# Cross-attention and expert FFN: the first slots' rows turned around the last batch's value product, and the last batches' side work reordered

**Profile.** The page is one execution under the profiler, slowest core; times in us unless marked ns, Lnnn a source line. Parts: engine busy times, 40 slices in busy tenths (PEclk is TensorE's granted clock), DMA queues, the critical chain, the costliest instruction groups (busy, mean ns, idle before and its releaser), DMA issues.

```text
span 302.1 us, 8446 instructions
## 1 busy us (share of the span) xinstructions
PE 284.9 (94%) x3021; PEld 218.0 (72%) x3021; DVE 179.8 (60%) x423; ACT 139.0 (46%) x295; POOL 146.4 (48%) x397
## 2 busy tenths in 40 slices
PE   6899999999999999997789899999999999999992
PEld 5777777787878788865689789558498565576771
DVE  2456888878787778897758621453371255660720
ACT  1466655566555666552534307144533343335240
POOL 5788677776777675586704571222222211111012
PEclk9999999999999999999999999999999999999999
DMA  5995345455551011136324979988599688775000
GB/s 152 322 342 185 102 133 166 150 159 173 174 176 40 36 38 37 37 99 248 109 75 153 338 242 380 406 328 311 189 352 399 215 310 294 273 273 191 18 20 17
DMA packets 29961, 57.88 MB, mean 192 GB/s; under 512 B 2909, under 2 KB 18399, under 8 KB 29792
## 3 DMA queue, kind: packets, MB, share of 16 engines
q1 hardware_dynamic: 26624, 50.34, 48.0%
q0 software_dynamic: 2304, 6.82, 7.1%
q10 hardware_dynamic: 992, 0.17, 0.4%
HBM read 51.04 MB, written 6.55 MB: 191 GB/s over the span
## 4 chain that ended last, share of the span: by engine, by line
PE 74%; DVE 15%; POOL 4%; DMA 2%; issue 2%; POOLq 0%; ACT 0%; DVEq 0%; ACTq 0%
PE scores_all L1450 11%; PE scores_all L1447 9%; PE bank L1408 7%; DVE peaks L773 7%; PE scores_all L1420 6%; PE scores_all L1150 5%; PE bank L1285 5%; PE bank L1278 4%; PE scores_all L1254 4%; PE bank L1420 4%; PE scores_all L1408 3%; PE bank L1235 3%; PE bank L1210 3%; PE bank L1169 2%; PE bank L1219 2%
## 5 line engine op out<-in xcount | busy, mean ns | idle before, releaser
L497 POOL DMA_INDIRECT out<-y_sb,scatter_i x18 | 18.3, 1015 | 92.7 <-DVE y_sb L1101 91.8
L773 DVE TENSOR_REDUCE peaks<-scores_all 128x16 f32<-128x2048 f32 x16 | 36.6, 2289 | 1.4 <-PE scores_all L1150 1.3
L1450 PE MATMUL scores_all<-w_sb,hT 128*128 x160 | 36.8, 383 | 0.5 <-issue 0.5
L595 ACT ACTIVATE shared<-scores_all 128x2048 f32<-128x2048 f32 x16 | 30.1, 1878 | 12.5 <-PE scores_all L1254 12.5
L1450 PEld LDWEIGHTS scores_all<-w_sb,hT 128*128 128x128 f32 x160 | 29.6, 190 | 8.0 <-issue 4.4
L1101 DVE TENSOR_TENSOR y_sb<-inputs,scores_all 128x256 f32<-128x256 f32 x18 | 7.6, 420 | 42.0 <-issue 23.0
L654 ACT ACTIVATE hT<-hT 128x512 f32<-128x512 f32 x16 | 10.1, 630 | 42.2 <-DVE hT L1079 42.0
L577 ACT ACTIVATE shared<-bank,bk_pair,own 128x128 f32<-128x128 f32 x64 | 24.1, 457 | 10.3 <-PE bank L1210 10.3
L503 POOL DMA_INDIRECT inputs<-records,gather_i x18 | 17.8, 990 | 9.7 <-issue 4.6
L632 ACT ACTIVATE hT<-bank,b_sb 128x128 f32<-128x128 f32 x48 | 13.5, 372 | 13.7 <-PE bank L1408 13.5
L590 ACT COPY shared<-bank 128x256 f32<-128x256 f32 x16 | 6.0, 374 | 29.6 <-PE bank L1244 29.6
(11 more groups left out here) (255 smaller groups left out, 650.1 us busy)
## 6 DMA issues: line engine op xcount, KB each, us to landing
w_own<-in_w SPq DMA_DIRECT2D x18, 1024.0 KB, 7.0
shared<-in_w SPq DMA_DIRECT2D x12, 1024.0 KB, 7.5
w_sb<-in_w SPq DMA_DIRECT2D x8, 1024.0 KB, 6.0
records<-record SPq DMA_DIRECT2D x16, 256.0 KB, 2.3
inputs<-in_x SPq DMA_DIRECT2D x3, 512.0 KB, 7.7
inputs<-in_ctxT SPq DMA_DIRECT2D x3, 512.0 KB, 7.3
b_sb<-in_b SPq DMA_DIRECT2D x1, 1024.0 KB, 9.1
inputs<-records,gather_i POOLq DMA_INDIRECT x18, 4.7
```

The source lines that it names most:

```text
L595: ins = a.activation(probsT.rearrange("p j h k -> p (j h k)"), scores_all[:], ACT.Exp, scale=SCALE)
L773: ins = v.tensor_reduce(spots, scores_all[:].rearrange("p (j c i k) -> p j c i k", j=STRIPS, c=KC, k=P), AX_X, ALU.max)
L1450: ins = t.matmul(Y_BANK[s % 2][:, 0:D], hT[:, s % 2, c], w2_flat[:, bass.ds(e * (FC * D) + c * D, D)], start=(c == 0), stop=(c == FC - 1))
```

**Timings so far.**

| what | before |
|---|---|
| time, median of three runs | 305.37 us (302.83 to 305.51) |
| the profiled execution: its own time | 303.96 us |
| the profiled execution: span | 302.1 us |
| TensorE busy | 284.9 us (94%) |
| VectorE / ScalarE / GpSimd busy | 60% / 46% / 48% |
| TensorE in the chain that ended last | 74% |
| VectorE in the same chain | 15% |
| granted TensorE clock | 9 tenths or more in every slice (mean 0.998) |

**Task.**

```python
def reference(x, ctx, ...):                     # x, ctx: 16 x 128 x 256, float32
    x = x + xattn(layernorm(x), ctx)
    return x + ffn(layernorm(x))

def xattn(q_in, ctx):                           # 16 heads of 16
    Q, K, V = q_in @ Wq.T + bq, ctx @ Wk.T + bk, ctx @ Wv.T + bv     # split into heads
    p = softmax(einsum('bhqd,bhkd->bhqk', Q, K) / sqrt(16))
    return merge_heads(einsum('bhqk,bhkd->bhqd', p, V)) @ Wo.T + bo

def ffn(x):                                     # 8 experts, 256 -> 1024 -> 256
    expert_id = argmax(x @ wr + br)             # one expert a token
    y = gelu(x @ w1[e] + b1[e]) @ w2[e] + b2[e] # for every expert e
    return y of expert_id
```

**Patch.** There are seven edits. (1) TensorE turns the rows of slot 0 before the value product of batch 15, and those of slot 1 after it; the turn of batch 13's normalized rows moves between two halves of slot 0's first up product. (2) Batch 14's output projection goes to K's PSUM bank (`O_BANK`), so that the value product of batch 15 waits for the first transpose of batch 14's weighed values (`turned_done`) and no longer for its residual (`x1_done`); route(13), which writes K's bank, waits for that residual. (3) ScalarE copies slot 0's rows before it loads the Gelu table and slot 1's after it, and batch 13's rows after both. (4) On VectorE the choice of the early tokens moves behind batch 13's residual and statistics. (5) `keep_used` is cut in two: `keep_places` and the ids come after `weigh(15)`, the rest after the last normalization. (6) GpSimd's bias addition of batch b waits until VectorE has divided batch b-1's values. (7) The load of the fifth block of up weights (n = 4) waits for slot 3's gather, which before was waited for by the sixth.

```diff
--- before.py
+++ after.py
@@ -202,6 +202,7 @@
         scores_all = psum("scores_all", [P, STRIPS * 512])
         banks = [scores_all[:, 512 * j:512 * (j + 1)] for j in range(STRIPS)] + [psum(f"bank{i}", [P, 512]) for i in range(4, 8)]
         S_BANK, U_BANK, K_BANK, M_BANK, V_BANK = banks[0:4], banks[4], banks[5], banks[6], banks[7]
+        O_BANK = (U_BANK, K_BANK)
         H_BANK, Y_BANK = (banks[0:2], banks[4:6]), banks[2:4]
 
         w2_flat = w2_sb[:].rearrange("p e c d -> p (e c d)")
@@ -340,9 +341,10 @@
                 for n in range(EARLY, BLOCKS):
                     if n == EARLY:
                         sp.wait_ge(sm["slots_done"], 2)
+                    if n == EARLY + 1:
+                        sp.wait_ge(gathered_in[EARLY], 16)
                     if n == first_load[first_split]:
                         sp.wait_ge(sm["slots_done"], 3)
-                        sp.wait_ge(gathered_in[EARLY], 16)
                     load_up_weights(n)
             for i in range(Y_RING):
                 sp.wait_ge(y_out[i], 16 * ((SLOTS - 1 - i) // Y_RING + 1))
@@ -440,6 +442,7 @@
                 if b == 0:
                     pool.wait_ge(sm["bo_done"], 1)
                 pool.wait_ge(sm["xn_done"], b + 1)
+                wait_for(pool, "weighed_done", b)
                 g.tensor_tensor(x_all[:, b], x_all[:, b], bo_all[:], ALU.add).then_inc(sm["xb_done"], 1)
 
             pool.wait_ge(sm["consts_pool"], 2)
@@ -687,10 +690,10 @@
                 if live(b - 2) and b < NB - 1:
                     take_x2T(b - 2)
 
+            take_xe(0)
             a.activation(warm[:], minus_half[:], ACT.Gelu)
+            take_xe(1)
             take_x2T(NB - 3)
-            take_xe(0)
-            take_xe(1)
             take_logits(NB - 3)
             take_x2T(NB - 2)
             act.wait_ge(sm["bias_in"], 16 * 3)
@@ -800,7 +803,7 @@
                 dve.wait_ge(sm["xb_done"], b + 1)
                 if b >= RECORDS:
                     dve.wait_ge(record_out[b % RECORDS], b // RECORDS * 16)
-                v.tensor_tensor(record[:, b % RECORDS, 0:D], U_BANK[:, 0:D], x_all[:, b], ALU.add).then_inc(sm["x1_done"], 1)
+                v.tensor_tensor(record[:, b % RECORDS, 0:D], O_BANK[b == NB - 2][:, 0:D], x_all[:, b], ALU.add).then_inc(sm["x1_done"], 1)
 
             stats_x(0)
             masks()
@@ -865,15 +868,17 @@
                 v.tensor_tensor(chosen[:], hit[:], tok1[:, 0:FIRST].unsqueeze(2).broadcast_to(by_slot), ALU.mult)\
                     .then_inc(sm["chosen_done"], 1)
 
+            def keep_places():
+                dve.wait_ge(sm["chosen_done"], 1)
+                v.tensor_scalar(low_i[:, 0:FIRST], rank_i[:, 0:FIRST], UNIT - 1, None, ALU.bitwise_and)
+                link(v.tensor_scalar(unit_i[:, 0:FIRST], rank_i[:, 0:FIRST], UNIT.bit_length() - 1, None, ALU.logical_shift_right))
+                v.tensor_copy(low[:, 0:FIRST], low_i[:, 0:FIRST])
+                link(v.tensor_copy(unit[:, 0:FIRST], unit_i[:, 0:FIRST]))
+
             def keep_used():
-                dve.wait_ge(sm["chosen_done"], 1)
                 link(v.tensor_scalar(early_ends[:, PAD:], ends[:, 3, PAD:], float(UNITS), float(UNITS * EARLY), ALU.mult, ALU.min))
                 link(v.tensor_tensor(less[:, 0], early_ends[:, PAD:], early_ends[:, PAD - 1:PAD + E - 1], ALU.subtract))
                 v.tensor_scalar(full_base[:], less[:, 0], -1.0, float(UNITS * EARLY), ALU.mult, ALU.add)
-                v.tensor_scalar(low_i[:, 0:FIRST], rank_i[:, 0:FIRST], UNIT - 1, None, ALU.bitwise_and)
-                link(v.tensor_scalar(unit_i[:, 0:FIRST], rank_i[:, 0:FIRST], UNIT.bit_length() - 1, None, ALU.logical_shift_right))
-                v.tensor_copy(low[:, 0:FIRST], low_i[:, 0:FIRST])
-                v.tensor_copy(unit[:, 0:FIRST], unit_i[:, 0:FIRST])
                 link(v.tensor_tensor(early_part[:], onehot[:, 0:FIRST], less[:, 0:1].broadcast_to([P, FIRST, E]), ALU.mult))
                 link(v.tensor_reduce(early_units[:], early_part[:], AX_X, ALU.add))
                 link(v.tensor_tensor(early_flag[:], unit[:, 0:FIRST], early_units[:], ALU.is_lt))
@@ -1022,13 +1027,14 @@
                     find_early_places()
                 if b == FIRST + 4:
                     place_early_rows(FIRST // 2, FIRST)
-                    choose_early_tokens()
                 if live(b - 1):
                     residual(b - 1)
                     stats_x1(b - 1)
-            keep_used()
+                if b == FIRST + 4:
+                    choose_early_tokens()
+            weigh(NB - 1)
+            keep_places()
             spread_ids(0)
-            weigh(NB - 1)
             residual(NB - 1)
             stats_x1(NB - 1)
 
@@ -1048,6 +1054,7 @@
 
             normalize_last()
 
+            keep_used()
             keep_low()
 
             with nc.vector.register("dve_0") as r0, nc.vector.register("dve_1") as r1, \
@@ -1158,7 +1165,10 @@
             def weigh_values(b):
                 pe.wait_ge(sm["exp_done"], b + 1)
                 pe.wait_ge(sm["v_taken"], b + 1)
-                wait_for(pe, "x1_done", b)
+                if b == NB - 1:
+                    pe.wait_ge(sm["turned_done"], NB - 1)
+                else:
+                    wait_for(pe, "x1_done", b)
                 if b == 0:
                     pe.wait_ge(sm["bo_done"], 1)
                     pe.wait_ge(sm["consts_pool"], 4)
@@ -1193,6 +1203,8 @@
                 wait_for(pe, "q_taken", b + 5)
                 wait_for(pe, "k_taken", b + 4)
                 wait_for(pe, "logits_taken", b)
+                if b == NB - 3:
+                    pe.wait_ge(sm["x1_done"], NB - 1)
                 if b == 0:
                     pe.wait_ge(sm["wr_in"], 16)
                 bank = (V_BANK if b < NB - 3 else K_BANK if b < NB - 1 else M_BANK)[:, D:D + E]
@@ -1281,8 +1293,10 @@
 
             def project_o(b):
                 pe.wait_ge(sm["o_done"], b + 1)
+                if b == NB - 2:
+                    pe.wait_ge(sm["k_taken"], NB)
                 for c in range(KC):
-                    ins = t.matmul(U_BANK[:, 0:D], oT[:, c], wo_sb[:, c], start=(c == 0), stop=(c == KC - 1))
+                    ins = t.matmul(O_BANK[b == NB - 2][:, 0:D], oT[:, c], wo_sb[:, c], start=(c == 0), stop=(c == KC - 1))
                 ins.then_inc(sm["y_ready"], 1)
 
             def project_bv():
@@ -1376,14 +1390,12 @@
                 if live(b - 1):
                     project_o(b - 1)
 
-            weigh_values(NB - 1)
-            turn_x1(NB - 3)
-
             def turn_xe(s):
                 pe.wait_ge(gathered_in[s], 16)
                 if s == 0:
                     pe.wait_ge(sm["v_taken"], NB)
                     pe.wait_ge(sm["ids_taken"], 1)
+                    pe.wait_ge(sm["logits_taken"], NB - 3)
                 if s > 0:
                     pe.wait_ge(sm["xeT_taken"], s)
                 for c in range(KC):
@@ -1455,8 +1467,11 @@
                 pe.wait_ge(sm["w2_in"], 16 * E)
                 pe.wait_ge(sm["slots_done"], 1)
                 turn_xe(0)
+                weigh_values(NB - 1)
                 turn_xe(1)
-                up(0, 0, 4)
+                up(0, 0, 2)
+                turn_x1(NB - 3)
+                up(0, 2, 4)
                 project_o(NB - 1)
                 route(NB - 3)
                 turn_x1(NB - 2)
```

**After the run.** Faster: a run takes 0.95% less time than it did.

| what | before | after |
|---|---|---|
| time, median of 20 runs each | 303.69 us (302.01 to 307.49) | 301.00 us (299.42 to 302.92) |
| the profiled execution: its own time, its span | 303.96 us, 302.1 us | 301.09 us, 299.2 us |
| ratio of the times | | 0.9905, 95% interval 0.9884 to 0.9925 |

The change takes 0.95% off (0.75% to 1.16%), about 2.9 us. All ratios here leave out the slow executions, those more than 1.5% above the fastest of their kernel, so they differ a little from the quotient of two medians. The kernel before, known from three runs as 305.37 us, came to 303.69 us over twenty, so the forecast of 303.1 us (301.3 to 305.2) was too high, though its difference of 2.3 us lay near the measured one.

The account below looks back on a forecast made before the run. The prediction took TensorE, busy for 94% of the span, to bound the kernel. Its terms summed as 2.1 - 0.2 + 0.4 = 2.3 us saved, giving 303.1 us, with a range of 301.3 to 305.2 us.

Parts of the forecast that it names:

- difference of 2.3 us: Whole kernel: 2.1 us from the end of attention, less 0.2 us for later bookkeeping, plus 0.4 us from slot 3's gather.
- the bias delay: GpSimd's bias addition in each batch: its delay touches GpSimd and VectorE only, where TensorE does not wait; no gain counted.
- the held load: Fifth load of up weights: holding it frees the queues for slot 3's gather, taking 0.4 us of its 1.07 us wait.
- The terms at attention's end: End of attention, three terms: earlier last maxima, earlier last value product, TensorE filled while VectorE weighs; 2.1 us in all.
- the last maxima: End of attention: batch 13's residual and statistics fill VectorE's 1.00 us wait, so the maxima start about 0.6 us earlier.
- the last output projection: End of attention on TensorE: it should start at about 149.7 us, 2.1 us earlier, the whole shift there.
- The bookkeeping: The early ranks' bookkeeping: its later part may push the last batches' choice back by 0.2 us.
- the strongest way to a slower kernel: GpSimd's queries and slot 4's fifth weights delayed: 3 us of new waits, about 306.5 us; slower by over 1%: chance 0.04.

**Why the prediction was wrong.**

**The main cause of the gain** is the reordering at the end of attention (edits 1 to 5). With it alone the kernel took 302.25 us against 303.93 us for the kernel before, ratio 0.9933 (0.9895 to 0.9971), and TensorE came from the last scores to the count of the last ranks in 20.16 us instead of 22.50 us. The second cause is the delay of the bias addition. The fifth load of up weights, held back until slot 3's rows are gathered, works against both: in the first traces it took back 1.7 us.

**The base was too high.** The forecast subtracted 2.3 us from 305.37 us, the median of three runs. Over twenty runs the kernel before took 303.69 us, and single runs lay between 302.01 and 307.49 us. From 303.69 us the same subtraction gives 301.4 us, beside the 301.00 us measured. This step put the measured time outside the range. A base of three runs that differ by 2.7 us called for a range reaching further down. That the difference of 2.3 us came out near the measured 2.9 us is in part luck: of its other terms the bias delay was too low and the held load too high, and the two errors offset each other.

**The terms at attention's end were right, and on the low side.** The forecast moved the last maxima 0.6 us ahead by filling a wait with batch 13's residual: it was 0.97 us (TensorE's turn of the maxima waited 0.17 us instead of 1.16 us). It put the last output projection 2.1 us ahead of its old place: counted from the last scores it was 3.0 us. Not seen was that TensorE then came too early for GpSimd: it waited 0.71 us for batch 14's normalized rows, which GpSimd makes only after its three gathers, batch 13's normalization and the bias. 2.3 us were left, beside the forecast's 2.1 - 0.2 = 1.9 us. The bookkeeping moved behind the last normalization, priced at 0.2 us, cost nothing that shows: TensorE began the count of the last ranks without a wait, in both kernels.

**The bias delay was priced at nothing, and it was worth about 0.9 us.** The forecast said that it touches only engines that TensorE does not wait for. In the kernel before, GpSimd's addition began together with VectorE's division or up to 0.2 us ahead of it in four to six batches of each trace, mostly every second one, and there the division took 0.82 to 1.01 us. Its timeline in one of them:

```profile
117.55 0.73 POOL L443 TENSOR_TENSOR inputs<-inputs,bo_all 128x256 f32<-128x256 f32 x1
117.67 0.89 DVE L791 TENSOR_TENSOR shared<-shared,recips 128x256 f32<-128x256 f32 x1
118.59 0.45 DVE L795 STREAM_TRANSPOSE oT<-shared 128x256 f32<-128x256 f32 x1
119.09 0.73 PEld L1285 LDWEIGHTS bank<-w_all,oT 128*128 128x128 f32 x4 [0.24 <-DVE oT L795]
```

and in the changed kernel, for the same batch:

```profile
115.12 0.42 DVE L794 TENSOR_TENSOR shared<-shared,recips 128x256 f32<-128x256 f32 x1
...
115.69 0.74 POOL L446 TENSOR_TENSOR inputs<-inputs,bo_all 128x256 f32<-128x256 f32 x1 [0.65 <-DVE shared L794]
115.95 0.58 DVE L827 TENSOR_TENSOR logits<-logits,br_sb 128x80 f32<-128x80 f32 x1
```

The division took 0.89 us where it takes 0.42 us by itself, the transpose behind it came late, and TensorE's weight load waited 0.24 us for it: a wait that does not stand in TensorE's matmul rows, but is repeated. In the three traces of the kernel before these waits of the weight load add up to 1.74, 1.10 and 1.40 us, and from the third batch's scores to the fourteenth's those traces are 1.9, 1.2 and 1.5 us longer than the mean of 89.26 us with the delay: the more such batches, the longer. With the delay the addition falls on other work. The step over the 80 numbers of the choice of experts takes 0.58 us instead of 0.20 us, and with the delay alone the value products of two batches then waited 0.22 and 0.27 us for the residual; 0.6 us came back so in the last batches. The delay alone, added to the kernel before, gave a ratio of 0.9977 (0.9944 to 1.0010), which includes 1; that it is a gain rests on the stretches, 1.5 us in the mean less 0.6 us. The Trainium skill, in "SBUF — State Buffer", section "Who interferes with whom", says that a VectorE tensor_tensor with both inputs in SBUF contends with GpSimd's reads. The trace agrees: 0.89 us beside the addition, 0.42 us without it.

**The held load had the wrong sign.** The forecast gave 0.4 us to holding the fifth load, for a gather that finds the queues free. The gather's part is true and larger: slot 3's rows came without the wait of 1.07 us, which makes that stretch 1.15 us shorter than without the hold. But the held megabyte then goes out at about 169 us, directly ahead of the weights of slot 5. Slot 5's second block landed 15.1 us after its issue, with the load not held 13.1 us in one trace and 12.4 us in another; one more load ahead of it accounts for 2.6 us at the rate measured there. It landed at 186.58 us, and TensorE, which had stood 2.56 us before slot 5, went on at 186.67 us. The hold put into the kernel before alone moved the stretch from slot 3 to slot 5 from 15.80 to 18.65 us, and taking it out of the changed kernel brought it from 18.68 back to 15.81 us; so the stand is the hold's. The forecast named this way for slot 4 only, as the strongest way to a slower kernel. The Trainium skill, in "DMA: Bandwidth & Descriptors", section "Queues, rings and completion order", says that on each DMA engine descriptors are consumed in ring order. The landings agree: with the held load put in directly ahead, slot 5's second block took 15.1 us instead of 13.1 us.

**How large the hold's price is on average stays open.** Three traces of the changed kernel show stands of 2.56, 2.33 and 1.52 us. Over the timed runs the changed kernel was 0.6 us slower than without the hold (-0.1 to 1.2 us), an interval that includes 0. One way in which the hold may also protect: one of the seven traces without it, of the kernel before, waited 1.85 us for slot 3's gather and then ran slot 2's down product at half the clock, 2.4 us in all, and none of the four with it waited there. But behind the stand of 2.33 us the clock fell too, and slot 5's product took 5.35 us instead of 3.65 us. The traces are too few to weigh the one against the other. Leaving out the time before the third batch's scores, three traces of the kernel before took 273.1, 272.4 and 275.1 us and three of the changed kernel 271.2, 272.4 and 269.7 us, a difference of 2.4 us in the mean beside the timed 2.9 us.

**What to carry to other kernels.**

Count an engine's collision in every batch, not only the waits over half a microsecond: a two-input operation of VectorE beside one of GpSimd made TensorE's weight load wait 0.17 to 0.37 us in each hit batch, and showed best as one operation with two durations. When a transfer is held back so that another can pass, look at what is queued behind it and at the slack of each of those: here slot 5's weights had landed only 0.1 to 0.3 us before TensorE wanted them in three of the seven traces without the hold. A median over several transfers counts only the landings that the trace has: one answer for three loads read 10.6 us where the load in question took 13.1 us. And take the base of a forecast from as many runs as its scatter asks for.

**What the runs showed of the hardware.**

- TensorE's granted clock fell to the 1.2 GHz level after waits of 1.16, 1.85 and 2.33 us, each in one trace, and by no means each time: the wait of 1.16 us stands in four traces besides (1.15 or 1.16 us) without a fall, and the stand of 2.56 us had none either. One such fall cost 1.6 to 1.7 us here. So a wait has a second price beyond its length, in some executions.
- A load of one megabyte of weights landed 5.0 us after issue when little else was under way (the fourth load of the changed kernel) and 15.1 us after it behind the held load and other transfers, with the DMA engines moving 379 GB/s in all in between.
- The first 29 us vary by 2.6 us between executions. In the four traces in which the third batch's scores start after 30 us, the granted clock averaged 0.68 or 0.69 between 10 and 20 us; in the seven others it was 1.00 there. The spread of 2.6 us is more than any one of the edits is worth, and cutting the traces at the same instructions separates it.
